# The order of the work behind unit 0's spectral return, with 14 instead of 21 feed-forward pieces quantized ahead of it

## The chip, the cores and the metric

The kernel runs on all 8 cores of one Trainium2 chip. Each core computes 4 of the 32 sequences with its own copy of every weight and table; the cores exchange nothing. The metric is the device time of the slowest core, in microseconds (us), as the median of several executions.

## The reference, cut to what matters

A tokenizer turns spherical coefficients into a field of 256 tokens with 512 features: a Legendre sum over 257 orders, and then an inverse real Fourier transform. One layer follows: a gated delta net (a recurrence over the tokens) and a feed-forward block whose weights are quantized to three values by groups of 128 inputs.

```
coeff = complex(xi[..., 0], xi[..., 1]) * sqrt_eig
h = irfft(einsum('nlm,mlk->nkm', coeff, pct), n=512, norm='forward')
...
q, k, v = silu(causal_dwconv(x @ w.T))          # 4 taps
S = S * exp(g_t); S = S + k_t (v_t - k_t S) * b_t; o_t = q_t S
h = h + (rmsnorm(o) * silu(gate)) @ o_proj_w.T
...
scale = mean(abs(w of one group of 128)) + 1e-5
wq = clip(round(w / scale), -1, 1) * scale
h = h + (silu(x @ wq_gate.T) * (x @ wq_up.T)) @ wq_down.T
```

## The kernel before

**The units.** The 256 tokens of a sequence are two blocks of 128, and the 4 sequences are two pairs. A unit is one block of one pair: units 0 and 1 are block 0, units 2 and 3 block 1 (the text counts them as block 1 and block 2 of the Legendre sums). Each unit goes through transform, norm, projections, delta net, output projection, second norm and feed-forward.

**The Legendre part.** For each of the two blocks of tokens 32 table steps run (the word `L`). A step takes one 1 MB table from HBM, loaded by SyncE into a ring of `T_RING = 3` buffers, and 32 small TensorE matmuls (line 238). A load waits until the buffer's former step has been summed (line 214 and 215). Every second step ScalarE copies a bank out (line 246) and SyncE or ScalarE stores it to an array `z` in HBM (line 256). When all 32 steps of a block are stored, ScalarE loads the orders of one unit back (line 811: word `z.0` for unit 0, `z.1` for unit 1), and the transform `dft0`, `dft1` (line 564) makes tokens of them. The first table of block 2 is not asked for until unit 0's orders are back:

```
for s in range(L_STEPS):
    if s == H_STEPS:
        sp.wait_ge(z_loaded[0], 16)
    lg.load(sp, s)
```

In `dft` for unit 0 TensorE also runs 16 and 26 matmuls whose results nobody reads (`rehearse`, line 548), while the last stores and the load are under way.

**The weights.** All weight pieces are 128 x 512 and 256 KB. GpSimd loads them into a ring of 4 (`w_raw`, line 1365, `load_piece`), each load behind the release of a buffer. A piece of the attention weights (word `a`, 20 of them) is split into two halves by ScalarE (line 819) and VectorE (line 1029). A feed-forward piece (word `m`, 33 of them and 2 more words, since the last part lags by `M_LAG = 2`) is quantized: ScalarE takes the sums of its absolute values (line 826), VectorE compares it (lines 1036 to 1043), GpSimd subtracts (line 1382), TensorE turns it with 4 matmuls (line 767), and ScalarE copies it out (line 836).

**The order.** A written table, `ORDER`, gives one sequence of words, and each of the engines runs the parts of the words that it has, in that sequence. A word never overtakes another on an engine; across engines only semaphores bind. The other words that the text needs: `nx`, `xt` norm and transposed tokens; `k0` to `v1` the projections (line 529, 24 matmuls each), with taps on VectorE (line 1160); `sk`, `sq`, `sv` the silu; `ss` squares (ScalarE, then GpSimd line 1316); `norm` their sums (line 620); `kk`, `qk` Gram matrices (line 642); `gk`, `gq` their scaling; `lb` masks on GpSimd (line 1330); `vt` transposes (line 660); `gate0`, `gate1` the gate (line 529, 12 matmuls each); `t0`, `ct`, `tct` the inversion of a triangular matrix; `F` one feed-forward slice, gate and up (line 735, 16 matmuls); `d` its down product (line 749, 6 matmuls); `E` ends the last slice's elementwise chain, whose last part is `hid_lo` on GpSimd (line 1359); a `d` waits for the `hid_lo` of its slice.

Of the kernel before, what the change touches and what calls it, by code (L numbers as in the profile page):

```python
# [56 lines left out]


ORDER = """
L m L L setup m L m L L L m L L m m m L m L L m m L L L m m m L L L L m L m m L L L L m L L m L a L L m m a m L a a L a L a a a  # L60
z.0 a dft0.0 a dft1.0 nx.0 L m a L xt.0 a L k0.0 ba.0 L k1.0 L a z.1 sk.0 bb.0 q0.0 q1.0 a L decay.0 sq.0 L v0.0 L v1.0 L ss.0 L a
sv.0 kk.0 L a vt.0 norm.0 gk.0 qk.0 L gate1.0 t0.0 gq.0 L ct1.0 L tct1.0 lb.0 a dft0.1 ct2.0 L a tct2.0 a dft1.1 ct3.0 L nx.1 L
cr.0 gate0.0 tct3.0 xt.1 ct4.0 L k0.1 tct4.0 ba.1 L k1.1 ct5.0 bb.1 q0.1 tct5.0 L q1.1 sk.1 sq.1 L L v0.1 ct6.0 L decay.1 tct6.0
cr.1 v1.1 w0.0 w1.0 L a oa.0 o.0 L ss.1 og.0 L qk.1 kk.1 ot.0 norm.1 gq.1 L lb.1 gk.1 m L sv.1 h0.0 L L t0.1 h1.0 ln.0 m L vt.1
ct1.1 L ny.0 gate0.1 tct1.1 yt.0 ct2.1 z.2 m gate1.1 tct2.1 m dft0.2 dft1.2 ct3.1 tct3.1 F nx.2 ct4.1 tct4.1 xt.2 F ct5.1 ba.2
k0.2 k1.2 sk.2 tct5.1 bb.2 q0.2 q1.2 ct6.1 decay.2 tct6.1 v0.2 F v1.2 w0.1 w1.1 m o.1 kk.2 sq.2 oa.1 qk.2 sv.2 og.1 ss.2 m d
norm.2 z.3 gq.2 gk.2 gate0.2 F m lb.2 dft0.3 d ot.1 m vt.2 r.2 h0.1 d t0.2 m h1.1 ct1.2 F tct1.2 ln.1 dft1.3 gate1.2 ct2.2 F
tct2.2 nx.3 F d ct3.2 xt.3 F tct3.2 d m ba.3 k0.3 bb.3 ct4.2 m k1.3 tct4.2 q0.3 q1.3 d decay.3 v0.3 ct5.2 sk.3 d tct5.2 F sq.3
ny.1 ct6.2 v1.3 tct6.2 d m F w0.2 w1.2 m ss.3 sv.3 F o.2 oa.2 kk.3 lb.3 qk.3 norm.3 d gate1.3 gk.3 og.2 gq.3 ot.2 yt.1 gate0.3 F
h0.2 d t0.3 F d F h1.2 ct1.3 F vt.3 tct1.3 d ct2.3 F ln.2 d tct2.3 F d ny.2 ct3.3 d F tct3.3 d F d F ct4.3 d F tct4.3 F yt.2 ct5.3  # L70
d r.3 tct5.3 F d ct6.3 F d tct6.3 d w1.3 w0.3 F o.3 oa.3 og.3 F d d ot.3 F h0.3 F d F h1.3 d ln.3 F ny.3 d F d F d F yt.3 d d F F
d d F d F d F d F F d d F F d F d d F d E d d
"""


# [1380 lines left out]
```

## Time and profile before

| | |
|---|---|
| time, median of 3 runs | 577.09 us (577.05 to 581.24) |
| the profiled execution's own time | 577.53 us |
| its span, on the slowest core (core 1) | 575.6 us |
| spans of the 8 cores | 567.1 to 575.6 us |
| busy: PE / DVE / ACT / POOL | 477.9 / 332.3 / 295.5 / 232.5 us |
| moved by DMA | 91.80 MB |

PE is TensorE, DVE is VectorE, ACT is ScalarE, POOL is GpSimd and SP is SyncE; PEld is the weight load of TensorE. The profile shows one execution on its slowest core. Its time stands 0.44 us above the median of the runs, and 1.9 us above its span.

### The profile page before, as it was taken

To read this page: it belongs to the slowest core of one execution; us is meant where nothing else is said; L and a number is where in the kernel's file an instruction comes from. 1 tells how busy PE (TensorE), PEld (TensorE's weight loads), DVE (VectorE), ACT (ScalarE), POOL (GpSimd) and SP (SyncE) were. 2 spreads that over 40 slices of the span, in tenths; PEclk is the share of its full clock that TensorE was granted. 3 is DMA by queue.
4 is the path that set the end of the run, shared out by engine and by line. 5 is a ranking of instruction groups with operands and counts; after the bars stand their busy time and mean duration, and the time that the engine had idled before them with its cause. 6 is when DMAs were issued, how large, how long until landed. Compare 5 with 4: busy or idle time off the path is not lost.

```text
span 575.6 us, 12574 instructions; the slowest of 8 cores (567.1 to 575.6 us)
## 1 busy us (share of the span) xinstructions
PE 477.9 (83%) x4830; PEld 358.2 (62%) x4830; DVE 332.3 (58%) x855; ACT 295.5 (51%) x821; POOL 232.5 (40%) x310
## 2 busy tenths in 40 slices
PE   0336566564879699999899999999999999999996
PEld 0225444443468587877578876688776777566672
DVE  0423532225357525565476988889835676578674
ACT  1025443235237533476356766576735666556773
POOL 2122541224220342007442177662354555366664
PEclk9965555556979899999898999999999999999999
DMA  8999999998699989689420011100000100000101
GB/s 226 335 333 342 329 336 334 331 335 277 205 326 328 323 308 318 236 302 310 171 76 1 2 38 56 38 2 0 2 2 1 38 1 1 37 2 1 37 2 38
DMA packets 19900, 91.80 MB, mean 159 GB/s; under 512 B 3776, under 2 KB 6208, under 8 KB 11520
## 3 DMA queue, kind: packets, MB, share of 16 engines
q1 hardware_dynamic: 14640, 74.73, 39.0%
q0 software_dynamic: 4240, 13.90, 7.1%
q10 hardware_dynamic: 960, 2.36, 1.4%
q8 instruction: 39, 0.64, 0.4%
q14 instruction: 21, 0.17, 0.1%
HBM read 86.78 MB, written 4.19 MB: 158 GB/s over the span
## 4 chain that ended last, share of the span: by engine, by line
PE 51%; DMA 21%; DVE 11%; ACT 5%; issue 4%; POOL 4%; SPq 2%; ACTq 0%; DVEq 0%; POOLq 0%
DMA table<-in_table 20%; PE bank L529 12%; PE bank L735 10%; PE bank L238 8%; PE bank L749 6%; PE bank L642 2%; PE bank L574 2%; DVE ch_k L1160 2%; PE bank L564 2%; PE bank L687 1%; DVE acc_u L1256 1%; SPq L256 1%; PE bank L675 1%; POOL acc_u L1354 1%; DVE ch_v L1160 1%
## 5 line engine op out<-in xcount | busy, mean ns | idle before, releaser
L238 PE MATMUL bank<-table,x_scaled 128*32 128x128 f32 x2048 | 95.6, 343 | 57.8 <-DMA table<-in_table 41.6
L238 PEld LDWEIGHTS bank<-table,x_scaled 128*32 128x32 f32 x2048 | 73.4, 136 | 73.8 <-issue 72.0
L1365 POOL DMA_DIRECT2D w_raw<-in_w_all x49 | 27.4, 559 | 149.4 <-DVE w_below L1043 99.6
L1354 POOL TENSOR_TENSOR acc_g<-acc_g 128x256 f32<-128x256 f32 x44 | 37.1, 843 | 64.1 <-DVE acc_g L1256 63.9
L735 PE MATMUL bank<-yt_hi,w_ternary 128*128 128x256 f16 x264 | 60.1, 274 | 0.9 <-DVE ch_v L1160 0.8
L735 PE MATMUL bank<-yt_lo,w_ternary 128*128 128x256 f16 x264 | 60.0, 274 | 0.0
L246 ACT ACTIVATE z_stage<-bank 128x512 f32<-128x512 f32 x32 | 19.1, 596 | 74.8 <-PE bank L238 74.7
L1256 DVE SCALAR_TENSOR_TENSOR acc_g<-bank,w_scale,acc_g 128x256 f32<-128x256 f32 x88 | 38.4, 478 | 32.6 <-ACT acc_g L957 32.6
L529 PE MATMUL bank<-xt_hi,wa_hi 128*128 128x256 f16 x192 | 52.4, 273 | 0.0
L529 PE MATMUL bank<-xt_hi,wa_lo 128*128 128x256 f16 x192 | 52.3, 273 | 0.0
L529 PE MATMUL bank<-xt_lo,wa_hi 128*128 128x256 f16 x192 | 52.3, 273 | 0.0
L1036 DVE TENSOR_SCALAR w_scale<-w_sum 128x4 f32<-128x4 f32 x33 | 9.7, 295 | 70.8 <-ACT w_above L826 70.5
L957 ACT ACTIVATE acc_g<-bank,w_scale 128x256 f32<-128x256 f32 x88 | 36.9, 471 | 23.6 <-PE bank L735 23.1
L1382 POOL TENSOR_TENSOR w_above<-w_above,w_below 128x512 f16<-128x512 f16 x33 | 38.5, 1168 | 17.4 <-DVE w_below L1043 16.7
L826 ACT ACTIVATE w_above<-w_raw 128x128 f16<-128x128 f32 x132 | 38.8, 299 | 11.6 <-DMA w_raw<-in_w_all 11.6
L1256 DVE SCALAR_TENSOR_TENSOR acc_u<-bank,w_scale,acc_u 128x256 f32<-128x256 f32 x88 | 38.3, 476 | 4.8 <-ACT acc_u L957 4.6
L957 ACT ACTIVATE acc_u<-bank,w_scale 128x256 f32<-128x256 f32 x88 | 36.9, 475 | 8.1 <-POOL hid_lo L1359 7.5
L1354 POOL TENSOR_TENSOR acc_u<-acc_u 128x256 f32<-128x256 f32 x44 | 32.8, 746 | 18.0 <-DVE acc_u L1256 17.9
L1359 POOL TENSOR_TENSOR hid_lo<-acc_u,hid_hi 128x256 f16<-128x256 f32 x44 | 30.2, 687 | 0.8 <-ACT hid_hi L968 0.8
L735 PEld LDWEIGHTS bank<-yt_hi,w_ternary 128*128 128x128 f16 x264 | 26.6, 101 | 6.2 <-DVE ch_v L1160 1.1
L1043 DVE SCALAR_TENSOR_TENSOR w_below<-w_raw,w_half 128x512 f16<-128x512 f32 x33 | 29.2, 884 | 0.0
L735 PEld LDWEIGHTS bank<-yt_lo,w_ternary 128*128 128x128 f16 x264 | 26.0, 98 | 5.1 <-issue 0.7
(212 smaller groups left out, 1166.1 us busy)
## 6 DMA issues: line engine op xcount, KB each, us to landing
table<-in_table SPq DMA_DIRECT2D x64, 1024.0 KB, 9.3
w_raw<-in_w_all POOLq DMA_DIRECT2D x53, 256.0 KB, 7.3
x_in<-in_x SPq DMA_DIRECT2D x1, 2056.0 KB, 12.2
out<-h SPq DMA_DIRECT2D x8, 256.0 KB, 2.1
z<-z_stage SPq DMA_DIRECT2D x112, 16.0 KB
z_tok<-z ACTq DMA_DIRECT2D x3, 512.0 KB, 4.7
dft_sb<-in_dft SPq DMA_DIRECT2D x1, 512.0 KB, 22.3
w_tok<-z ACTq DMA_DIRECT2D x1, 512.0 KB, 9.3
```

What stands on the lines that cost most here:

```text
L238: mm = self.nc.tensor.matmul(out, flat[:, j, m * R:m * R + GROUP], table[:, i, j, :], start=(j == 0 and m > 0), stop=(j == J - 1), tile_po ...
L529: mm = nc.tensor.matmul(out_ap, lhs[a](c), rhs[b](c), start=n == 0, stop=n == 3 * chunks - 1)
L735: mm = nc.tensor.matmul(bank(job, r)[:, sl(at * T, T)], wt[:, n, sl(c * P, P)], y[:, c, :], start=not last, stop=last)
L749: mm = nc.tensor.matmul(bank(job, r)[:, :], a[:, (r * FC + f) % FFN_RING, sl(j * P, P)], b, start=(f == 0 and n == 0), stop=(f == FC - 1 a ...
L826: ins = nc.scalar.activation(above[at][:, sl(c * P, P)], raw_of("m", i)[:, sl(c * P, P)], ACT.Abs, accum_out=w_sum[:, at, c:c + 1])
L957: ins = nc.scalar.activation(acc[kind][:, f_at(f, r) % 2, c, :], bank(job, r)[:, sl(c * T, T)], ACT.Copy, scale=group_scale(f, kind, c))
L1043: nc.vector.scalar_tensor_tensor(by_group(below[i % BELOW_RING][:, :]), w, -1.0, half, ALU.mult, ALU.is_gt).then_inc(compared, 1)
L1256: ins = nc.vector.scalar_tensor_tensor(part, bank(job, r)[:, sl(c * T, T)], group_scale(f, kind, 2 + c), part, ALU.mult, ALU.add)
L1354: nc.gpsimd.tensor_tensor(first, first, second, ALU.add).then_inc(sems[f"{kind}_sum"], 1)
L1359: nc.gpsimd.tensor_tensor(t["hid_lo"][:, at, :], acc["u"][:, f_at(f, r) % 2, 0, :], t["hid_hi"][:, at, :], ALU.subtract).then_inc(sems["hi ...
L1365: pool.dma_start(raw_of(kind, i), w_all[A_PIECES + i if kind == "m" else i]).then_inc(raw_loaded[n % RAW_RING], 16)
L1382: nc.gpsimd.tensor_tensor(tern, tern, below[i % BELOW_RING][:, :], ALU.subtract).then_inc(tern_set, 1)
```

## The change

Only the table `ORDER` changes. No instruction is added or taken away: the same words stand in another sequence, with the same counts.

```
@@ ORDER @@
-L m L L setup m L m L L L m L L m m m L m L L m m L L L m m m L L L L m L m m L L L L m L L m L a L L m m a m L a a L a L a a a
-z.0 a dft0.0 a dft1.0 nx.0 L m a L xt.0 a L k0.0 ba.0 L k1.0 L a z.1 sk.0 bb.0 q0.0 q1.0 a L decay.0 sq.0 L v0.0 L v1.0 L ss.0 L a
-sv.0 kk.0 L a vt.0 norm.0 gk.0 qk.0 L gate1.0 t0.0 gq.0 L ct1.0 L tct1.0 lb.0 a dft0.1 ct2.0 L a tct2.0 a dft1.1 ct3.0 L nx.1 L
+L m L L setup m L m L L L m L L m m m L m L L m m L L L m m m L L L L m L L L L L L L L a L L a L a a L a L a a a z.0 a dft0.0
+dft1.0 L L a nx.0 a xt.0 m k0.0 L a ba.0 a L k1.0 a L L bb.0 q0.0 q1.0 L sq.0 v0.0 L sk.0 decay.0 v1.0 kk.0 ss.0 m L a L a sv.0
+qk.0 norm.0 gk.0 m L z.1 vt.0 gate1.0 gq.0 t0.0 dft0.1 L lb.0 ct1.0 L tct1.0 a dft1.1 m L nx.1 ct2.0 L tct2.0 gate0.0 ct3.0 L
...
-d d F d F d F d F F d d F F d F d d F d E d d
+F d F d F d F d F d d F F d d F F E d d d d
```

Counted in words: ahead of `z.0` stand 32 `L`, 8 `a` and 21 `m` before, and 32 `L`, 8 `a` and 14 `m` now. At the 42nd `L` 15 `a` and 22 `m` are past before, and 15 `a` and 16 `m` now. At the 55th `L` both have 19 `a`, and 22 `m` before against 21 now; at the 64th both have 20 `a` and 24 `m`. `z.1` stands behind the 37th `L` before and behind the 43rd now; `dft0.1` behind the 46th before and the 43rd now. `kk.0` moves from behind the 42nd `L` to behind the 40th. The sequence of the later units changes too, by a few places for most words; `z.3` moves ahead of `norm.2`, for which its ScalarE part waits.

On TensorE, over the last 13 table steps of block 1 (16 matmul instructions a step), the difference reads:

```order
-L238 MATMUL bank<-table,x_scaled 32x128 x16
-L767 MATMUL bank<-ident,w_above 128x128 x8
-L238 MATMUL bank<-table,x_scaled 32x128 x64
-L767 MATMUL bank<-ident,w_above 128x128 x4
-L238 MATMUL bank<-table,x_scaled 32x128 x32
-L767 MATMUL bank<-ident,w_above 128x128 x4
-L238 MATMUL bank<-table,x_scaled 32x128 x48
-L767 MATMUL bank<-ident,w_above 128x128 x12
-L238 MATMUL bank<-table,x_scaled 32x128 x48
+L238 MATMUL bank<-table,x_scaled 32x128 x208
 L548 MATMUL bank<-masks 128x512 x42
```

The 28 transposes of seven pieces (x8, x4, x4, x12) leave this stretch, and 13 table steps stand in a row ahead of unit 0's transform.

On ScalarE, around the load of unit 1's orders (the DMA row `w_tok<-z`), before:

```order
L870 ACTIVATE ch_k<-bank,conv_w 128x256 x2
L819 ACTIVATE wa_hi<-w_raw 128x512
L811 DMA w_tok<-z 128x1024
L876 ACT_TABLE_LOAD
L876 ACTIVATE ch_k<-ch_k 128x4x256
```

and now:

```order
L876 ACTIVATE ch_v<-ch_v 128x4x256
L826 ACTIVATE w_above,w_sum<-w_raw 128x128 x4
L836 ACTIVATE w_ternary<-bank 128x512
L811 DMA w_tok<-z 128x1024
L914 ACTIVATE ch_v<-bank,small_pairs 128x4x128 x2
L902 ACTIVATE ch_q<-bank 128x2x256
L907 ACTIVATE inv<-bank 128x256
L844 ACTIVATE xn<-bank 128x256
```

The load moves from among the key projection's copies to behind the whole of q, k and v and behind a quantized piece; the copy of the transform that needs it (`xn<-bank`) now comes four ScalarE entries later.

## Rows read from the trace of the kernel before

**Rows 1.** Cores: span and mean granted TensorE clock.

```profile
core 1: 575.6 us, clock 0.893
core 4: 575.4 us, clock 0.905
```

**Rows 2.** Core 1 by stretch: length, busy us of each engine, clock, DMA.

```profile
20.00:145.00 125.00, 70.86 (x1113) 53.44 (x1114) 41.96 (x91) 46.06 (x203) 38.69 (x47) 0.58 0.97 325
175.00:200.00 25.00, 20.01 (x307) 16.45 (x305) 15.61 (x49) 16.95 (x29) 5.79 (x7) 0.97 1.00 325
200.00:230.00 30.00, 28.96 (x393) 23.61 (x391) 12.98 (x36) 11.14 (x22) 10.31 (x19) 0.97 0.96 314
230.00:260.00 30.00, 30.00 (x413) 24.54 (x409) 18.51 (x60) 17.46 (x32) 1.66 (x3) 1.00 0.74 262
400.00:520.00 120.00, 119.00 (x819) 84.97 (x818) 79.41 (x203) 71.50 (x176) 58.76 (x80) 1.00 0.03 10
```

**Rows 3.** DMA queues: packets, MB, share of the 16 engines' span.

```profile
q1 hardware_dynamic: 14640, 74.73, 39.0%
q0 software_dynamic: 4240, 13.90, 7.1%
```

**Rows 4.** TensorE timeline, steps 32, 33 and 42: start, length, wait.

```profile
140.70 1.93 PE L238 MATMUL bank<-table,x_scaled 128*32 128x128 f32 x32 [3.42 <-DMA table<-in_table]
...
160.34 0.27 PE L236 MATMUL bank<-table_last,x_scaled_last 128*32 128x128 f32 x1 [3.07 <-issue]
...
197.85 1.49 PE L238 MATMUL bank<-table,x_scaled 128*32 128x128 f32 x32 [3.26 <-DMA table<-in_table]
```

**Rows 5.** TensorE's waits, 145 to 270 us: total us, times, longest.

```profile
PE bank L238 <- DMA table<-in_table: 6.5, 3, 3.3
```

**Rows 6.** SyncE timeline: first table loads of block 2.

```profile
153.53 13.47 SPq L215 DMA_DIRECT2D table<-in_table  x5
```

**Rows 7.** TensorE timeline, from `vt.0` on.

```profile
203.46 1.09 PE L660 MATMUL bank<-cst,ch_v 128*128 128x128 f32 x8
...
205.20 2.03 PE L642 MATMUL bank<-ch_q,ch_k 128*128 128x128 f32 x16
207.16 1.08 PE L238 MATMUL bank<-table,x_scaled 128*32 128x128 f32 x32
...
211.08 1.08 PE L238 MATMUL bank<-table,x_scaled 128*32 128x128 f32 x32
...
214.64 1.94 PE L564 MATMUL bank<-dft_sb,w_tok 128*128 128x256 f32 x8
216.42 0.55 PE L675 MATMUL bank<-inv,work 128*128 128x64 f32 x4
...
268.66 0.40 PE L767 MATMUL bank<-ident,w_above 128*128 128x128 f16 x4
268.98 1.08 PE L238 MATMUL bank<-table,x_scaled 128*32 128x128 f32 x32
...
275.81 1.08 PE L238 MATMUL bank<-table,x_scaled 128*32 128x128 f32 x32 [2.04 <-DMA table<-in_table]
```

**Rows 8.** The loads of orders from `z` (line 811), landing times over all four.

```profile
L811 ACTq DMA_DIRECT2D w_tok<-z x1: 350/350/350, 177.3 to 177.3; - x1
...
DMA to landing us min/median/max: 3.9/5.4/9.3
```

**Rows 9.** VectorE, one of a piece's four instructions: busy us, mean ns.

```profile
L1043 DVE SCALAR_TENSOR_TENSOR w_below<-w_raw,w_half 128x512 f16<-128x512 f32 x33 | 29.2, 884 | 0.0
```

**Rows 10.** TensorE timeline, its longest waits in the last 20 us.

```profile
563.01 0.39 PE L749 MATMUL bank<-wl_hi,hid_hi 128*128 128x512 f16 x1 [0.35 <-POOL hid_lo L1359]
569.44 0.39 PE L749 MATMUL bank<-wl_hi,hid_hi 128*128 128x512 f16 x1 [1.74 <-POOL hid_lo L1359]
```

**Rows 11.** The chain that ended last, over the last slice: start, us.

```profile
564.48 1.76 PE bank L735 x16
...
569.44 1.47 PE bank L749 x6
```

More of the change, by code:

```diff
@@ L59 @@
 ORDER = """
-L m L L setup m L m L L L m L L m m m L m L L m m L L L m m m L L L L m L m m L L L L m L L m L a L L m m a m L a a L a L a a a
-z.0 a dft0.0 a dft1.0 nx.0 L m a L xt.0 a L k0.0 ba.0 L k1.0 L a z.1 sk.0 bb.0 q0.0 q1.0 a L decay.0 sq.0 L v0.0 L v1.0 L ss.0 L a
-sv.0 kk.0 L a vt.0 norm.0 gk.0 qk.0 L gate1.0 t0.0 gq.0 L ct1.0 L tct1.0 lb.0 a dft0.1 ct2.0 L a tct2.0 a dft1.1 ct3.0 L nx.1 L
-cr.0 gate0.0 tct3.0 xt.1 ct4.0 L k0.1 tct4.0 ba.1 L k1.1 ct5.0 bb.1 q0.1 tct5.0 L q1.1 sk.1 sq.1 L L v0.1 ct6.0 L decay.1 tct6.0
@@ L64 @@
[L64 to L71, printed above, removed]
@@ L72 @@
-d d F d F d F d F F d d F F d F d d F d E d d
+L m L L setup m L m L L L m L L m m m L m L L m m L L L m m m L L L L m L L L L L L L L a L L a L a a L a L a a a z.0 a dft0.0
+dft1.0 L L a nx.0 a xt.0 m k0.0 L a ba.0 a L k1.0 a L L bb.0 q0.0 q1.0 L sq.0 v0.0 L sk.0 decay.0 v1.0 kk.0 ss.0 m L a L a sv.0
+qk.0 norm.0 gk.0 m L z.1 vt.0 gate1.0 gq.0 t0.0 dft0.1 L lb.0 ct1.0 L tct1.0 a dft1.1 m L nx.1 ct2.0 L tct2.0 gate0.0 ct3.0 L
+tct3.0 xt.1 ct4.0 m L tct4.0 k0.1 ct5.0 L ba.1 L k1.1 cr.0 a sk.1 q0.1 m L L q1.1 tct5.0 L a sq.1 v0.1 ct6.0 m L tct6.0 L bb.1
@@ new lines @@
+v1.1 w0.0 w1.0 oa.0 og.0 ss.1 o.0 L m L kk.1 sv.1 L a ot.0 decay.1 lb.1 qk.1 norm.1 gq.1 cr.1 gk.1 L L m h0.0 L t0.1 h1.0 m ct1.1
+vt.1 L L ln.0 ny.0 gate0.1 tct1.1 yt.0 ct2.1 z.2 m gate1.1 m tct2.1 dft0.2 dft1.2 ct3.1 tct3.1 nx.2 F ct4.1 tct4.1 xt.2 F ct5.1
+ba.2 k0.2 k1.2 sk.2 bb.2 tct5.1 q0.2 q1.2 ct6.1 decay.2 tct6.1 v0.2 F v1.2 w0.1 w1.1 m oa.1 o.1 sq.2 ss.2 m z.3 og.1 d kk.2 sv.2
+qk.2 norm.2 gq.2 gate0.2 lb.2 gk.2 ot.1 m F dft0.3 d m r.2 vt.2 h0.1 d t0.2 m h1.1 ct1.2 ln.1 F tct1.2 dft1.3 gate1.2 ct2.2 F nx.3
@@ new lines @@
+tct2.2 F d ct3.2 xt.3 F tct3.2 ba.3 k0.3 k1.3 bb.3 ct4.2 m d m tct4.2 q0.3 q1.3 decay.3 v0.3 d ct5.2 sk.3 d tct5.2 F ct6.2 v1.3
+sq.3 tct6.2 m d F w0.2 ny.1 w1.2 ss.3 m o.2 oa.2 sv.3 kk.3 norm.3 lb.3 qk.3 gk.3 og.2 gq.3 F vt.3 ot.2 d yt.1 gate0.3 F h0.2 d
+t0.3 d ct1.3 F tct1.3 h1.2 F gate1.3 d ct2.3 ln.2 F tct2.3 F d F d ct3.3 F tct3.3 d F ny.2 d ct4.3 d F F tct4.3 d F yt.2 ct5.3 d
+r.3 F tct5.3 d F ct6.3 d tct6.3 d F w1.3 w0.3 F oa.3 d o.3 og.3 d F d ot.3 F h0.3 F d F h1.3 ln.3 d F d ny.3 F d F yt.3 d d F d F
```

## The prediction, made before the changed kernel ran

> **What bounds the kernel now.** I read the spans of the cores first, then the busy time by stretch, and then TensorE's timeline for its waits. The stretches [rows 2] show three regimes. Up to 145 us the DMA engines are 97% busy at 325 GB/s while TensorE works 70.9 of 125 us: the tables and weight pieces set the pace, and the last table step of block 1 starts at 140.70 after 3.42 us of waiting for its table [rows 4]. From 153.53, when SyncE may ask for block 2's tables [rows 6], to step 42 at 197.85 the tables still bound it: TensorE waits 3.07 us at step 33 [rows 4] and 6.5 us in three more waits, the last of them the 3.26 at step 42 [rows 4, 5], 9.6 us in all. (The 3.07 is labelled issue, but it stands right behind the first request for tables, so I read it as the first table's landing.) From 200 on TensorE is 28.96 of 30 us, 30.00 of 30 and later 119 of 120 us busy, while the DMA share falls to 0.74 and then 0.03 [rows 2]. So bytes count up to 198 us, and TensorE's work counts from there.
>
> The cores differ by 8.5 us in span; the metric follows cores like 1 and 4 [rows 1], whose waits for tables after the return are the longest.
>
> **Part 1: seven pieces fewer ahead of the return, a gain.** Nothing but DMA bounds that stage, so a piece costs there what its packets occupy. The weight queue q0 holds 7.1% of 575.6 us for its 53 pieces [rows 3], 40.9 / 53 = 0.77 us a piece. Seven pieces: **-5.4 us** at the return of unit 0's orders. By bytes over the stretch's rate it is the same: 7 x 0.262 MB / 325 GB/s = 5.6 us. The 3% in which the DMA engines were idle allow up to 3.7 us more if the quantization held up some table steps; the small side is 4.5 us, if 13 table steps in a row run the three-buffer ring a little below the rate. I take 5.4. The same way a table costs 39.0% x 575.6 / 74.73 = 3.00 us per MB, 3.15 us each.
>
> **Part 2: the same up to step 42, and where the seven pieces go.** Up to the 42nd step the changed order has consumed one piece more since the return than before (9 against 8, by the counts in the section on the change), +0.8 us, and unit 1's orders (0.5 MB, 1.6 us by the rate of q1) are not loaded yet, -1.6 us. Step 42 should start at 197.85 - 5.4 + 0.8 - 1.6 = 191.6. `kk.0` (2.0 us of TensorE at the rate of `qk.0` [rows 7]) and two pieces' transposes now stand ahead of it, inside the 9.6 us of waits, so they cost nothing.
>
> **Part 3: unit 1's transform, the new wait.** On TensorE now follow, with lengths from the starts in [rows 7]: step 42 (1.0), `qk.0` (2.0), `norm.0` and `vt.0` (1.7, 203.46 to 205.20), a piece (0.3), step 43 (1.0), `gate1.0` and `t0.0` (2.9, from the end of the step at 207.16 to 211.08): 8.9 us, so TensorE stands at `dft0.1` at 200.5. `z.1` is issued by ScalarE only behind the copy-out of the piece (about 0.6 us), which stands behind step 42, `qk.0`, `norm.0` and the transposes: at 191.6 + 4.1 + 0.6 = about 196.3. Landing took 3.9 to 9.3 us [rows 8]; the 9.3 was this very load, issued at 177.3 among the table loads, and that is its surrounding again. I take 9.3: it lands at 205.6, TensorE stands 5.1 us, and `dft0.1` ends at 205.6 + 1.8 = 207.4. Queued behind this wait on TensorE is everything, step 44 first; the tables run on until all three buffers are full. VectorE's own chain (a piece's comparison and GpSimd's subtraction stand ahead of `lb.0` and `t0.0`) ends near 201, hidden by the same wait.
>
> Before, `dft0.1` ended at 216.42 [rows 7] with three more table steps and `ct1.0`, `tct1.0` done. By [rows 7] these are 1.0 (207.16) and 3.6 (211.08 to 214.64), 4.6 us. The changed kernel at the same amount of work: 207.4 + 4.6 = 212.0, so **-4.4 us**, with three of the seven pieces' transposes in it. The other four cost 268.98 - 268.66 = 0.32 us each [rows 7] where TensorE is the bound: **+1.3 us**. That leaves -3.1. With a landing of 3.9 to 5.4 us the wait is nearly gone and this sum is about -7.
>
> The Trainium skill, "DMA: Bandwidth & Descriptors", section "Anatomy of one DMA", puts a transfer at about 2 us plus its bytes over 436 GB/s; for 0.5 MB an estimate of 3.2 us, by which the wait at `dft0.1` would vanish. The same page, "Issuing engines are not separate DMA queues", says that transfers of all engines interleave on the same 16 DMA engines, which agrees with 9.3 us in table traffic and speaks for the longer wait.
>
> **Part 4: block 2's later steps.** The seven pieces' 5.4 us of DMA now fall mostly between steps 42 and 64. From 230 to 260 the DMA share is 0.74 [rows 2], so this stretch alone has 7.8 us free: no cost. Check by the floor: tables may be asked for from 148.1, 32 x 3.15 + 22 pieces x 0.77 + 1.6 + about 3 us of stores end at 270.5, while TensorE comes to its last step at about 280. One wait of 2.04 us for a table remains at 275.81 [rows 7], because steps stand close together; the new order may drop it or keep it: -2 to +2, taken as 0. VectorE has the most to do per moved piece: two instructions of at most 0.88 us [rows 9] and two of some 0.3, 2.4 us, or 17 us for the seven in a stretch of 100 us in which it was about half busy; hidden while TensorE has queued work.
>
> **Part 5: the later units.** TensorE idles about 1% there. The reordering cannot gain more than the 3 us that are idle between 285 and 520, and may lose some; `z.3` now makes ScalarE wait for `norm.2` while TensorE runs `kk.2` and `qk.2`, but TensorE's next words need nothing of ScalarE that is late by more than a copy. 0, from -1 to +3.
>
> **Part 6: the tail, a gain.** The last `d` waits 1.74 us for the last slice's `hid_lo`, since only one other `d` of 1.47 us stands between: from the last `F`'s end at 566.24 to 569.44 its chain takes 3.2 us [rows 10, 11]. Now three `d`, 4.4 us, stand there. **-1.7 us**; two pairs `F F` close together may return part of it: 0 to -1.7.
>
> **Sum.** -3.1 + 0 + 0 - 1.7 = -4.8 us. Against the profiled execution's 577.53 it is 572.7, against the median, which is 0.44 us less, **572.3 us**, -0.8%. A change under 1% (5.8 us) can hardly be told from none here.
>
> **Rivals.**
> A. *Quick landing.* If `z.1` lands in 4 to 5.4 us, or the first stage gives back its 3% as well, the sum goes to -8 to -10: **568.5 us**. For it: three of four loads of orders were that quick. Against it: the one in table traffic wasn't.
> B. *The gain is eaten after the return.* Tables stay the bound: cores return 5.4 us sooner, but the pieces' loads come in a cluster around steps 41 to 50, in a stretch with 96 to 100% DMA share [rows 2], and the stalled TensorE at `dft0.1` fills the ring and stops the table queue. Each us that the ring stands full is paid again. With 4 us so lost, and no gain in the tail: **577 us**.
> C. *Slower: unit 1 starves.* `z.1` sits on ScalarE behind a piece whose copy needs TensorE, which needs GpSimd's square sums, and TensorE can't pass `dft0.1`. If the load lands later than about 208.7, the 3.1 us are gone; with the tail's gain, later than 210.4. That is a landing of 14 us, or square sums late by 5 us behind the two pieces on GpSimd. Landing in 9.3 us and with sums late by 14 us the kernel takes about **581 us** (572.3 plus the 9 us of the 14 that the forecast's own wait of 5.1 doesn't cover). Against it: the sums' chain needs only `q` and `k`, done before step 40.
> D. *The order does nothing it says.* The counts ahead of `z.0` are in the order of the instructions, so this can only be if the first stage isn't bound by bytes; the 3.42 us wait for the last table speaks against it. It would give 577 too, and is in B.
>
> **Numbers.** Forecast, -2.5 to -7 (570 to 574.5 us): 0.50. A: 0.24. B: 0.19. C: 0.07. The border of 1% (571.3 us) cuts the forecast's own range: about a third of it lies under. Faster by over 1%: 0.24 + 0.16 = 0.40; within 1%: 0.55; slower by over 1%: 0.05. The range reaches half into A and over most of B: 567 to 578.5 us.
>
> **What would show it.** In the changed profile: unit 0's transform starts at about 148 instead of 153.56; step 42 at about 191.6; a wait of TensorE for `w_tok<-z` of about 5 us at `dft0.1`, which ends near 207; the last table step at about 280 to 281 instead of 284; the wait of 1.74 us before the last `d` gone. The return at the same time would mean that part 1 is wrong; waits for tables behind step 50 would mean B; TensorE waiting for GpSimd at `norm.0` or for a late `z.1` would mean C.

## The result and the profile after

The changed kernel takes 587.5 us in the median of 4 runs (585.64 to 598.75) against 577.07 us: ratio 1.0144, 95% interval 1.0099 to 1.0188. By that ratio it is slower by 8.3 us, where 4.8 us less was predicted. In some executions of any of these kernels cores of one die take some per cent longer (cores 0 and 1 in the profiled one here, of 598.75 us); they count in the medians given in us, but not in the ratios, so that experiment 4 below has a median of 587.76 us with three of them and 585.23 us without.

Core 7, on the other die, is read here. Its span is only 1.8 us longer than before (574.9 us), so its rows show where the time goes and not the whole of the loss; for that the first experiment below is read in medians over all cores, with the same order up to `z.2`.

First the spans of the cores, then core 7 by stretch (length; busy us of PE, PEld, DVE, ACT and POOL; clock; DMA share; GB/s), to be read against [rows 2].

```profile
core 5: 584.6 us, clock 0.889
...
core 7: 576.7 us, clock 0.899
```

```profile
20.00:145.00 125.00, 73.42 (x1106) 53.50 (x1107) 31.52 (x66) 36.49 (x144) 28.91 (x37) 0.58 0.95 317
175.00:200.00 25.00, 22.41 (x314) 19.33 (x312) 20.59 (x56) 18.07 (x42) 8.74 (x11) 1.00 0.86 303
200.00:230.00 30.00, 23.89 (x292) 17.64 (x291) 15.66 (x31) 10.17 (x34) 9.15 (x13) 0.89 0.77 254
230.00:260.00 30.00, 29.30 (x432) 24.59 (x432) 22.62 (x67) 19.55 (x50) 7.59 (x13) 1.00 0.90 312
400.00:520.00 120.00, 119.01 (x816) 84.38 (x815) 79.84 (x199) 72.25 (x178) 60.61 (x82) 1.00 0.03 10
```

The stretch from 200 to 230 is the new one: TensorE works 23.89 us there instead of 28.96, at a clock of 0.89 instead of 0.97, and the DMA share falls to 0.77, which fits a ring of tables that nobody empties while TensorE stands. VectorE is busy for 20.59 of 25 us just ahead of it (15.61 before). From 400 on nothing differs.

SyncE's first table loads of block 2 on core 7, the answer to [rows 6]:

```profile
146.40 10.84 SPq L215 DMA_DIRECT2D table<-in_table  x5
```

TensorE's waits on core 7 from 143 to 270 us (total, times, longest), against [rows 5]:

```profile
PE bank L651 <- DVE inv L1208: 5.0, 1, 5.0
PE bank L238 <- DMA table<-in_table: 2.9, 3, 1.3
PE bank L574 <- DVE xn L1076: 2.9, 1, 2.9
PE bank L660 <- DVE nt L1200: 2.1, 1, 2.1
```

The waits for tables have shrunk from 6.5 to 2.9 us; waits for VectorE have taken their place. TensorE's timeline on core 7 around the place where before stood [rows 7]:

```profile
191.54 2.05 PE L642 MATMUL bank<-ch_q,ch_k 128*128 128x128 f32 x16
194.12 0.60 PE L620 MATMUL bank<-cst,z_tok 128*128 128x1 f32 x4 [0.53 <-POOL z_tok L1318]
...
199.11 0.66 PE L660 MATMUL bank<-cst,ch_v 128*128 128x128 f32 x4 [2.06 <-DVE nt L1200]
...
207.32 0.69 PE L651 MATMUL bank<-cst,inv 128*128 128x128 f32 x2 [4.96 <-DVE inv L1208]
207.80 3.62 PE L564 MATMUL bank<-dft_sb,w_tok 128*128 128x256 f32 x8
211.35 1.15 PE L238 MATMUL bank<-table,x_scaled 128*32 128x128 f32 x32
```

`norm.0` (L620) is where it was forecast; `t0.0` (L651) comes 13.2 us later. Before, on core 1, it was 6.4 us (204.39 to 210.77). The wait of 4.96 us is not for unit 1's orders but for `inv`, a VectorE instruction. And the transform behind the idle time runs in 3.62 us, before in 1.94 [rows 7]: behind the idle time the granted clock is at its lower level (0.50, that is 1.2 instead of 2.4 GHz), as this stretch of core 7 shows:

```profile
207.80:211.40 3.60, 3.60 (x13) 2.41 (x16) 0.00 (x0) 0.39 (x1) 0.00 (x0) 0.50 0.07 20
```

Who made `inv` late? VectorE's timeline and GpSimd's, same core, same time:

```profile
191.99 1.30 DVE L1036 TENSOR_SCALAR w_scale<-w_sum 128x4 f32<-128x4 f32 x1 [0.56 <-ACT w_above L826]
...
193.39 1.22 DVE L1040 TENSOR_TENSOR w_above<-w_raw,w_half 128x512 f16<-128x512 f32 x1
194.53 0.68 DVE L1043 SCALAR_TENSOR_TENSOR w_below<-w_raw,w_half 128x512 f16<-128x512 f32 x1
195.14 2.70 DVE L1029 SCALAR_TENSOR_TENSOR wa_lo<-w_raw,wa_hi 128x512 f16<-128x512 f32 x2
...
203.26 4.00 DVE L1208 TENSOR_TENSOR inv<-cst,work 128x256 f32<-128x256 f32 x1 [2.21 <-POOL work L1330]
```

```profile
201.45 1.16 POOL L1382 TENSOR_TENSOR w_above<-w_above,w_below 128x512 f16<-128x512 f16 x1
202.56 2.54 POOL L1330 TENSOR_TENSOR work<-nt,masks 128x256 f32<-128x256 f32 x4
205.07 1.91 POOL L1330 TENSOR_TENSOR w_tok<-nt,masks 128x256 f32<-128x256 f32 x3
```

Two things show. First, the chain `norm.0`, VectorE's `nt`, GpSimd's masks (L1330), VectorE's `inv` is now threaded through two pieces: their comparisons (L1036 to L1043) and a split attention piece (L1029) stand ahead of `nt` on VectorE, and the subtraction (L1382, 1.16 us) stands directly ahead of the first mask on GpSimd. Second, `inv` needs the first mask alone, but GpSimd runs all seven back to back from 202.56 to 206.98, and VectorE's instruction ends at 207.26: 4.00 us, on all eight cores. In the trace of before it takes 0.88 us on all eight, and there GpSimd runs the same seven masks in a row too (core 1):

```profile
207.47 0.88 DVE L1208 TENSOR_TENSOR inv<-cst,work 128x256 f32<-128x256 f32 x1 [0.78 <-POOL work L1330]
```

```profile
206.76 2.74 POOL L1330 TENSOR_TENSOR work<-nt,masks 128x256 f32<-128x256 f32 x4 [0.42 <-DVE nt L1200]
209.47 1.92 POOL L1330 TENSOR_TENSOR w_tok<-nt,masks 128x256 f32<-128x256 f32 x3
```

So the row of masks alone doesn't make the 4.00 us. What differs is how GpSimd comes to the first mask: before it had stood 0.42 us for `nt`, now it comes straight from the subtraction. The fourth experiment tests the hold itself by making GpSimd pause.

The load of unit 1's orders, against [rows 8], and TensorE's last waits, against [rows 10] (core 7):

```profile
L811 ACTq DMA_DIRECT2D w_tok<-z x1: 349/349/349, 195.5 to 195.5; - x1
...
DMA to landing us min/median/max: 3.9/4.8/10.3
```

```profile
567.28 0.39 PE L749 MATMUL bank<-wl_hi,hid_hi 128*128 128x512 f16 x1 [0.18 <-POOL hid_lo L1359]
570.49 0.39 PE L749 MATMUL bank<-wl_hi,hid_hi 128*128 128x512 f16 x1 [1.74 <-POOL hid_lo L1359]
```

### The profile page after: what moved, and what is told of

It reads as the page before. It is cut to its first block, busy times and chain, and to the rows that moved or that the text cites. A ratio compares the mean times of both kernels' runs of the same rounds, so it can differ in the third digit from the quotient of the medians.

```text
span 596.9 us, 12574 instructions; the slowest of 8 cores (575.4 to 596.9 us)
## 1 busy us (share of the span) xinstructions
PE 500.9 (84%) x4830; PEld 374.2 (63%) x4830; DVE 342.0 (57%) x855; ACT 294.5 (49%) x821; POOL 232.0 (39%) x310
## 4 chain that ended last, share of the span: by engine, by line
PE 58%; DMA 18%; DVE 10%; ACT 6%; issue 5%; POOL 2%; SPq 0%; ACTq 0%; DVEq 0%
DMA table<-in_table 15%; PE bank L529 14%; PE bank L735 10%; PE bank L238 10%; PE bank L749 6%; PE bank L642 3%; DMA w_tok<-z 2%; PE bank L564 2%; PE bank L687 2%; PE bank L675 2%; PE bank L574 2%; DVE ch_k L1160 1%; DVE ch_q L1160 1%; PE bank L685 1%; PE bank L695 1%
## 5 line engine op out<-in xcount | busy, mean ns | idle before, releaser
L238 PE MATMUL bank<-table,x_scaled 128*32 128x128 f32 x2048 | 101.1, 360 | 49.2 <-DMA table<-in_table 28.8
L238 PEld LDWEIGHTS bank<-table,x_scaled 128*32 128x32 f32 x2048 | 78.4, 143 | 66.6 <-issue 64.6
L1354 POOL TENSOR_TENSOR acc_g<-acc_g 128x256 f32<-128x256 f32 x44 | 37.4, 851 | 60.3 <-DVE acc_g L1256 60.0
L529 PE MATMUL bank<-xt_hi,wa_hi 128*128 128x256 f16 x192 | 55.8, 291 | 0.2 <-issue 0.2
L529 PE MATMUL bank<-xt_hi,wa_lo 128*128 128x256 f16 x192 | 55.8, 291 | 0.0
L529 PE MATMUL bank<-xt_lo,wa_hi 128*128 128x256 f16 x192 | 55.8, 291 | 0.0
L1256 DVE SCALAR_TENSOR_TENSOR acc_g<-bank,w_scale,acc_g 128x256 f32<-128x256 f32 x88 | 38.4, 478 | 23.6 <-ACT acc_g L957 23.6
L1382 POOL TENSOR_TENSOR w_above<-w_above,w_below 128x512 f16<-128x512 f16 x33 | 38.3, 1160 | 21.2 <-DVE w_below L1043 20.5
L1029 DVE SCALAR_TENSOR_TENSOR wa_lo<-w_raw,wa_hi 128x512 f16<-128x512 f32 x16 | 11.9, 776 | 52.0 <-ACT wa_hi L819 51.8
L1036 DVE TENSOR_SCALAR w_scale<-w_sum 128x4 f32<-128x4 f32 x33 | 8.0, 241 | 47.2 <-ACT w_above L826 47.0
L735 PEld LDWEIGHTS bank<-yt_lo,w_ternary 128*128 128x128 f16 x264 | 26.1, 99 | 5.3 <-issue 0.6
## 6 DMA issues: line engine op xcount, KB each, us to landing
x_in<-in_x SPq DMA_DIRECT2D x1, 2056.0 KB, 11.9
w_tok<-z ACTq DMA_DIRECT2D x1, 512.0 KB, 13.6
```

What stands on the lines that cost most here:

```text
L238: mm = self.nc.tensor.matmul(out, flat[:, j, m * R:m * R + GROUP], table[:, i, j, :], start=(j == 0 and m > 0), stop=(j == J - 1), tile_po ...
L529: mm = nc.tensor.matmul(out_ap, lhs[a](c), rhs[b](c), start=n == 0, stop=n == 3 * chunks - 1)
L735: mm = nc.tensor.matmul(bank(job, r)[:, sl(at * T, T)], wt[:, n, sl(c * P, P)], y[:, c, :], start=not last, stop=last)
L1256: ins = nc.vector.scalar_tensor_tensor(part, bank(job, r)[:, sl(c * T, T)], group_scale(f, kind, 2 + c), part, ALU.mult, ALU.add)
L1354: nc.gpsimd.tensor_tensor(first, first, second, ALU.add).then_inc(sems[f"{kind}_sum"], 1)
L1382: nc.gpsimd.tensor_tensor(tern, tern, below[i % BELOW_RING][:, :], ALU.subtract).then_inc(tern_set, 1)
```

## The experiments

Each was run several times against the kernel before on the same chip (578.2 to 578.7 us there). Words of the order are quoted; what a diff doesn't show is unchanged. The first two halve the change at `z.2`.

**1. The changed order up to `z.2` only.** Ahead of `z.2` the changed table, behind it the one of before.

> The changed order up to the word z.2 (where both orders have run exactly the same words), the old order behind it. Theory 'chain' (the loss lies between kk.0 and t0.0 of unit 0, on the path square sums, norm.0, gk.0, lb.0, first subtraction of the inversion, into which two quantized pieces were put): as slow as the changed kernel, ratio to before about 1.013, 584 to 588 us. Rival 'later units' (the new order of units 2 and 3 costs it, with z.3 ahead of norm.2 and the denser F at the end): ratio about 1.00 or the forecast's 0.99.

Measured: 587.97 us, ratio 1.0161 (1.0121 to 1.0201).

**2. The changed order behind `z.2` only.**

> The old order up to z.2 and the changed order behind it: 21 pieces ahead of the return again. Theory 'chain': ratio 0.997 to 1.00 (the tail gains up to 1.7 us, the later order loses up to that), 574 to 578 us. Rival 'later units': ratio 1.01, 583 us or more.

Measured: 578.44 us, ratio 0.9995 (0.9977 to 1.0013). So the whole loss is made ahead of `z.2`, and the reordering of the later units and of the tail does nothing. The table divides the span by TensorE's milestones, in medians over the eight cores (us; in brackets TensorE's idle time), for these and later runs:

| kernel | to `dft0.0` | to `kk.0` | to `t0.0` | to `norm.1` | to `dft0.2` | to the end |
|---|---|---|---|---|---|---|
| before | 153.5 | 44.6 (9.4) | 11.9 (0.0) | 55.6 (1.0) | 26.8 (2.4) | 280.0 |
| 1, changed up to `z.2` | 148.4 | 40.7 (6.9) | 19.8 (7.5) | 64.1 (3.2) | 25.9 (3.0) | 281.7 |
| 4, GpSimd pauses | 148.0 | 41.0 (7.0) | 16.7 (3.8) | 65.0 (4.7) | 26.1 | 280.3 |
| 5, order alone | 153.8 | 41.4 (7.5) | 13.7 (1.5) | 60.3 (2.9) | 24.9 (2.2) | 280.3 |
| 7, late pieces alone | 147.9 | 42.6 (7.4) | 11.1 (0.0) | 65.8 (6.6) | 26.8 (1.6) | 280.7 |
| 9, pieces behind `z.2` | 147.6 | 42.2 (7.9) | 11.1 (0.0) | 57.0 (1.8) | 26.7 (2.3) | 303.6 |
| 14, four late pieces | 151.0 | 42.4 (8.7) | 11.1 (0.0) | 59.0 (2.6) | 26.7 (2.6) | 280.0 |

The return gives 5.1 us and the way to `kk.0` 3.9 (partly since words moved behind it); then the way to `t0.0` costs 7.9 and the way to `norm.1` 8.5.

**3. Two pieces off unit 0's chain.**

```
-ss.0 m L a L a sv.0 qk.0 norm.0 gk.0 m L z.1 ... L tct1.0 a dft1.1 m L nx.1 ct2.0 L tct2.0
+ss.0 L a L a sv.0 qk.0 norm.0 gk.0 L z.1 ... L tct1.0 m a dft1.1 m L nx.1 ct2.0 m L tct2.0
```

> The changed order with two m words moved: the one behind ss.0 and the one behind gk.0 go behind tct1.0 and ct2.0. Theory 'chain': on VectorE 2.1 us of each piece and on GpSimd 1.8 us of each leave the path between v1.0's taps and t0.0, so t0.0 comes 4 to 7 us earlier and TensorE's wait of 5 us for the subtraction is mostly gone; ratio to before 0.998 to 1.003, 576 to 579 us. Rival 'late z.1' (the load of unit 1's orders, issued at 195 and landing at 206, is what TensorE waits for anyway): t0.0 comes earlier but dft0.1 waits for w_tok, ratio stays within 2 us of the changed kernel's 1.0144. Rival 'later units': stays too.

Measured: 585.55 us, ratio 1.0116 (1.0085 to 1.0147). From `kk.0` to `t0.0` 6 us came back (19.8 to 13.9), and 3 of them were lost again up to `norm.1` (67.0), where the two pieces now stand. `inv` takes 0.88 us again on all eight cores, so the 6 us are the pieces' work and the hold together.

**4. GpSimd pauses for `inv`.** The changed kernel; behind the first mask of unit 0 GpSimd waits until VectorE has done `inv`.

```
             for lv in range(LEVELS):
                 nc.gpsimd.tensor_tensor(ct(lv, u), diag(nt), ...
+                if u == 0 and lv == 0:
+                    after(pool, "s0", u)
```

> The changed order, and GpSimd waits, for unit 0 alone, after the first of its seven mask products until VectorE's first subtraction of the inversion (4.00 us in the changed kernel's trace, 0.88 before) is done. If that subtraction is held by GpSimd's tensor instructions (both read SBUF) it takes about 0.4 us and t0.0 comes 3 us earlier: time 2 to 3 us less than the changed kernel, ratio about 1.008. If it is slow for another reason (waiting for data, for an earlier VectorE instruction) it stays near 4 us and the time stays.

Measured: 587.76 us, ratio 1.0127 (1.009 to 1.0163). VectorE's, GpSimd's and TensorE's timeline on its core 7:

```profile
201.19 0.42 DVE L1208 TENSOR_TENSOR inv<-cst,work 128x256 f32<-128x256 f32 x1 [2.21 <-POOL work L1330]
```

```profile
200.49 0.67 POOL L1330 TENSOR_TENSOR work<-nt,masks 128x256 f32<-128x256 f32 x1
201.70 1.92 POOL L1330 TENSOR_TENSOR work<-nt,masks 128x256 f32<-128x256 f32 x3 [0.54 <-DVE inv L1208]
```

```profile
201.67 0.44 PE L651 MATMUL bank<-cst,inv 128*128 128x128 f32 x2 [1.39 <-DVE inv L1208]
204.96 3.23 PE L564 MATMUL bank<-dft_sb,w_tok 128*128 128x256 f32 x8 [2.85 <-DMA w_tok<-z]
```

The instruction takes 0.42 us on all eight cores when GpSimd is still, and 4.00 without the pause: that GpSimd's masks hold it is shown. But what it costs is small: `t0.0` comes earlier, and TensorE then waits 2.85 us for unit 1's orders, the wait that was predicted, hidden until now behind the other one. The end moved by less than the intervals can tell.

**5. The order alone.** The changed order with all 21 pieces ahead of `z.0` again.

> The changed order behind z.0, but with all 21 pieces ahead of it again, as before: the reordering alone. Returns at 153.5 like before. If the seven pieces in the block 2 steps are the cause, TensorE's wait at t0.0 falls from 5 us to under 2 (two pieces of 2.1 us each on VectorE and 1.8 each on GpSimd are gone from the path) and the time is near before's, ratio 0.995 to 1.005. If the reordering itself is (the subtraction stands behind gq.0 and is held by GpSimd, z.1 is late), TensorE still waits 3 us or more between kk.0 and dft0.1 and the 5.3 us of the earlier return are missing too: ratio 1.01 or more.

Measured: 583.63 us, ratio 1.0100 (1.0067 to 1.0133). The new sequence by itself, with no piece moved, costs 5.8 us. TensorE waits for `w_tok<-z` 1.8 us in the mean of the cores and for GpSimd's square sums 1.6 us; in before neither is over 0.2. Not every core loses as much: the median core of an execution takes 2.7 us longer (575.2 us against 572.5 in before), the slowest, which is the metric, 5.8 us (581.7 against 575.9).

**6. Pieces alone, at the changed kernel's steps.** The order of before with 14 pieces ahead and seven behind steps 40, 42, 45, 48, 51, 54 and 57; `lb.0`, unit 0's masks, moved ahead of `qk.0`, as in 7, 10 and 12 to 15 too.

> The old order, with 14 pieces ahead of z.0, and the seven put behind the same table steps as in the changed order (40, 42, 45, 48, 51, 54 and 57); lb.0 is moved ahead of qk.0, which only GpSimd sees. The piece move alone. The return comes 5.3 us earlier, 2.2 us of transposes are added. If the pieces' place on the path is the cause: TensorE waits 2 to 6 us before t0.0, ratio 1.000 to 1.008. If the reordering is the cause: ratio 0.993 to 0.997.

Measured: 581.53 us, ratio 1.0058 (1.0039 to 1.0076). GpSimd comes to the masks without a pause on all eight cores, and `inv` takes 4.00 us on six of them and 0.88 us on two.

**7. Pieces alone, late.** As 6, but with the pieces behind unit 0's `t0`:

```
-L ct1.0 L tct1.0 a dft0.1 ... a dft1.1 ct3.0 L ... gate0.0 tct3.0 ... tct4.0 ba.1
+L ct1.0 L tct1.0 m a dft0.1 ... a dft1.1 m ct3.0 L ... gate0.0 m tct3.0 ... tct4.0 m ba.1
-... tct5.0 L ... cr.1 v1.1 ... og.0 L
+... tct5.0 m L ... cr.1 m v1.1 ... og.0 m L
```

> As the run before it, but the seven pieces go behind tct1.0, dft1.1, gate0.0, tct4.0, tct5.0, cr.1 and og.0, so none stands between the projections and t0.0. Theory 'chain': the earlier return is kept, -5.3 us and less table traffic up to step 42, +2.2 us of transposes: ratio 0.991 to 0.996, 573 to 576 us, the fastest of all. If instead an idle TensorE or the tables eat the gain wherever the pieces stand: ratio 0.998 to 1.005.

Measured: 581.4 us, ratio 1.0059 (1.0038 to 1.0080): a miss of both numbers. Here every piece is off unit 0's chain up to `t0.0` (11.1 us, no idle time), and the 5.3 us are lost all the same: from `t0.0` to `norm.1` it takes 10.2 us more than before, 5.6 of them idle time of TensorE. TensorE's waits on its core 1 from 200 to 285, and VectorE's timeline ahead of the first:

```profile
PE bank L675 <- DVE inv L1215: 2.2, 1, 2.2
PE bank L620 <- POOL z_tok L1318: 1.9, 1, 1.9
PE bank L687 <- ACT c_t L919: 1.4, 1, 1.4
```

```profile
218.37 0.79 DVE L1036 TENSOR_SCALAR w_scale<-w_sum 128x4 f32<-128x4 f32 x1 [0.59 <-ACT w_above L826]
...
219.26 0.70 DVE L1040 TENSOR_TENSOR w_above<-w_raw,w_half 128x512 f16<-128x512 f32 x1
219.88 0.77 DVE L1043 SCALAR_TENSOR_TENSOR w_below<-w_raw,w_half 128x512 f16<-128x512 f32 x1
220.57 0.47 DVE L1215 TENSOR_TENSOR inv<-inv,bank 128x128 f32<-128x128 f32 x2
```

The inversion's step (L1215) stands behind a piece that itself waited for ScalarE's sums; TensorE starts its `inv` matmul at 221.10 after 2.18 us (2.2 us in the mean of the eight cores, none in before), and from there to 227 its granted clock is at the lower level, 0.50. Each level of `ct` and `tct` is such a round trip TensorE, VectorE or ScalarE, TensorE, and here a piece in between lengthens one of them by 2.2 us. Besides the idle time, the 28 transposes are 2.2 of the 10.2 us (at the 0.32 us for four of [rows 7]).

**8. Experiment 3 with `z.1` ahead of `bb.0`.**

> The changed order with the two pieces off the path, as in the third run, and z.1 ahead of bb.0, where unit 1's orders land long before dft0.1. In the third run TensorE waited 2.2 us on average for them. Theory 'chain, then z.1': 2 us less than the third run, ratio 1.006 to 1.010. If table traffic takes back what the wait gives (the load of 0.5 MB comes among the tables): ratio as in the third run, 1.0116.

Measured: 583.07 us, ratio 1.0091 (1.0058 to 1.0125). Against experiment 3 the intervals overlap, although TensorE's wait for `w_tok<-z`, 2.2 us there in the mean of the cores, is gone.

**9. The seven pieces behind `z.2`.** The order of before with 14 pieces ahead and the seven behind `dft0.2`, `tct3.1`, `xt.2`, `k1.2`, `tct5.1`, `ct6.1` and `v1.2`.

> The order of before, but only 14 pieces ahead of unit 0's orders, and the seven others behind the load of unit 2's orders, among unit 2's transform, projections and the first slices; the stretch from unit 0's return to unit 2's load has no word more or less than before. Theory (the 5.3 us of the earlier return are lost because seven pieces cost 8 to 10 us among block 2's steps, in TensorE's, VectorE's and GpSimd's time): the return at 148, unit 2's transform about 5 us earlier than before, and the pieces then cost at least their 28 transposes (2.2 us) in the later stretch: 572 to 577, ratio 0.990 to 0.999. Rival (an earlier return gives nothing whatever stands behind it, since block 2's tables or the chain through units 0 and 1 set when unit 2 starts): unit 2's transform at the same time as before, and 579 to 582, ratio 1.002 to 1.006.

Measured: 596.01 us, ratio 1.0296 (1.0261 to 1.0330). The theory holds up to unit 2, which starts 7.8 us earlier than before (284.6 against 292.4 us, the sums of the table): the earlier return is worth its 5.9 us in full. The other 1.9 us aren't explained: between the return and unit 2 no transpose is left out, and most of it lies ahead of `kk.0` (42.2 us against 44.6, with 1.5 us less idle time). Then the pieces cost 23.6 us, 13.1 of them idle time of TensorE (22.7 us against 9.6). Core 1 of this kernel by stretch, and the corresponding one of before:

```profile
290.00:320.00 30.00, 22.64 (x191) 19.39 (x189) 24.37 (x58) 18.24 (x57) 10.44 (x13) 0.82 0.10 27
320.00:350.00 30.00, 23.88 (x166) 19.34 (x166) 27.53 (x63) 19.79 (x59) 17.98 (x20) 0.89 0.09 28
```

```profile
298.00:328.00 30.00, 28.25 (x259) 25.26 (x258) 24.14 (x73) 19.25 (x40) 6.82 (x9) 0.94 0.01 2
328.00:358.00 30.00, 29.91 (x192) 21.41 (x191) 25.16 (x59) 21.06 (x65) 21.08 (x25) 1.00 0.14 45
```

VectorE was busy for 49.3 of 60 us there before any piece was added. With them TensorE falls from 58.2 to 46.5 us, at clocks of 0.82 and 0.89 instead of 0.94 and 1.00. Its longest waits are there for VectorE (3.5 us at L629, 3.0 at L675, 2.5 at L574 on core 1, of which before has 0.8 at L574 and 0.3 at L675). No run left the pieces' work on one engine out here, so that VectorE is the cause is read from these waits and not shown as it is for the late pieces by 12 and 13.

**10. Only `lb.0` moved,** as in 6 and 7.

> The order of before with one word moved: the masks of unit 0 stand directly behind the scaling of its keys (as the two kernels with seven late pieces needed it), and nothing else. Theory: the move is harmless, 577 to 579, ratio 0.998 to 1.002, so what those two kernels lost is the pieces'. Rival: the masks on GpSimd hold up VectorE or TensorE here too, and this word carries their loss: 580 to 582, ratio 1.004 to 1.008.

Measured: 579.84 us, ratio 1.0003 (0.9974 to 1.0032). The loss of 6 and 7 is the pieces'.

**11. Changed order, seven pieces behind `z.2`.**

> The changed order, with 14 pieces ahead of unit 0's orders and seven others behind the load of unit 2's orders: the changed kernel without its pieces among block 2's steps. The order alone with 21 pieces ahead took 583.6 (ratio 1.010). Theory (the three parts add: order +5.8, return -5.3, pieces at their new place +2 to +4): 579 to 583, ratio 1.003 to 1.009. Rival (the new order's loss is one of tables that come too late for it, and goes when the return is earlier): 573 to 577, ratio 0.992 to 0.999.

Measured: 594.44 us, ratio 1.0281 (1.0241 to 1.0321): both theories missed, because their price for the pieces (2 to 4 us) was as wrong as in 9.

**12 and 13. Which part of a late piece costs.** Experiment 7 with work left out for pieces 14 to 20: in 12 GpSimd's subtraction, in 13 VectorE's two comparisons as well.

```
-            nc.gpsimd.tensor_tensor(tern, tern, below[...], ALU.subtract).then_inc(tern_set, 1)
+            if 14 <= i < 21:
+                pool.sem_inc(tern_set, 1)
+            else:
+                nc.gpsimd.tensor_tensor(tern, tern, below[...], ALU.subtract).then_inc(tern_set, 1)
```

> The kernel with seven late pieces in the order of before (e7_pieces_late, ratio 1.0059), with GpSimd's subtraction left out for those seven pieces, so their weights come out wrong; all else of them stays. Theory GpSimd (its subtractions hold VectorE and delay its own square sums, for which TensorE waits 1.9 us at the norm of unit 1): most of the idle time that the late pieces add, 5 of the 10 us, goes: 575 to 577.5, ratio 0.994 to 0.998. Theory VectorE and ScalarE (their own 2.4 and 1.6 us a piece stand in the chains of the inversion): less than 1.5 us goes, 580 to 582, ratio 1.003 to 1.006. The 2.2 us of transposes stay either way.

> The kernel before this one with VectorE's two comparisons of the seven late pieces left out too (wrong weights again); ScalarE's sums, TensorE's transposes, the copies and the loads stay. Theory VectorE: against the kernel without the subtraction alone another 3 to 5 us go, since the waits of 2.2 us for the inversion's VectorE step and of 1.4 us behind it vanish: ratio 0.992 to 0.996. Theory GpSimd: nothing more, within 0.2%. If both leave 1.003 or more, the price is TensorE's and ScalarE's (transposes, sums, copies) or the clock's.

Measured: 12: 579.36 us, ratio 1.0029 (1.0005 to 1.0052); 13: 575.73 us, ratio 0.9952 (0.9931 to 0.9973). From 7 to 12 it is 1.7 us with overlapping intervals, from 12 to 13 another 4.5 us with separate ones. So VectorE's comparisons are the larger price, and without VectorE's and GpSimd's part, which leaves the weights of seven pieces wrong, the kernel is 0.5% faster than before. The wait of 2.2 us for L1215 is 0.8 in 13, and from `t0.0` to `norm.1` it takes 60.0 us instead of 65.8.

**14. Four late pieces instead of seven.** 17 ahead, four behind `tct1.0`, `tct4.0`, `tct5.0` and `og.0`.

> The order of before with 17 pieces ahead of the return and four late ones (masks of unit 0 moved as in the kernel with seven). If each late piece costs the same (10 us for seven, against 0.77 given back), four lose 4/7 of 3.4 us: 580, ratio 1.0034. If the price grows with their number (the stretch has some slack, used up by the first few), four cost no more than they give back: 576.5 to 578.5, ratio 0.997 to 1.0005.

Measured: 577.4 us, ratio 0.9983 (0.9961 to 1.0004). Four cost no more than they give back (3.1 us at 0.77 a piece); whether it beats the kernel before isn't shown. It has the lowest time of the runs with all their work.

**15. Two pieces the other way.** The order of before with the two pieces behind `z.2` moved to `tct5.0` and `og.0`.

> The order of before with 21 pieces ahead, and two of the pieces behind unit 2's load moved the other way, to late steps of block 2. Seven more behind that load cost about 23 us, 3.3 us each; among the steps about 1.4 us. By these means two pieces would gain 3.8 us: 573 to 575.5, ratio 0.991 to 0.996. Rival (the 3.3 us are the price of crowding, and the first pieces there are free): the two cost 1 to 3 us in their new place and give nothing back: 579 to 581, ratio 1.002 to 1.005.

Measured: 580.92 us, ratio 1.0049 (1.0029 to 1.0068). Nothing came back where they had stood: from `norm.1` to `dft0.2` it takes 27.1 us (26.8 before), and 280.0 to the end in both. So, as far as these medians tell, the two had cost nothing behind `z.2`, and the 2.8 us are their price among the steps.

## Why the prediction was wrong

*Part 1, the return: right.* -5.4 predicted; the medians of the cores went from 153.5 to 148.2 us, and experiment 9 shows that it arrives in full at unit 2 if nothing is put in between.

*Part 2: nearly right.* `norm.0` on core 7 at 194.12, `z.1` issued at 195.5, on core 1 at 197.9 (196.3 predicted). Its count was off by one: ahead of the 42nd step stand 14 `a` before, not 15, so 9 pieces against 7, which by its own price adds another 0.8 us. And core 1 isn't the one that waits longest on the way to `kk.0`, as was read: it stands idle 9.6 us there, cores 3, 4 and 7 11.2 to 12.2. `kk.0` and the transposes did hide in the waits for tables, which fell to 2.9 us [rows 5].

*Part 3 failed in one sentence:* "VectorE's own chain (...) ends near 201, hidden by the same wait". The load of unit 1's orders behaved nearly as forecast (10.3 us to landing on core 7, 9.3 taken; 7.7 to 13.6 over the eight cores). The estimate of 3.2 us that the prediction worked out from the Trainium skill, "DMA: Bandwidth & Descriptors", section "Anatomy of one DMA", does not fit it; the page gives that sum for transfers issued by GpSimd, and ScalarE issues this one. But the other chain ended at 207.3, not 201. I had counted the pieces' work and none of its waiting: the two pieces sit at the two narrowest places of the chain from `norm.0` to `t0.0`, and GpSimd's masks hold `inv` up (experiment 4). TensorE stood 7.5 us between `kk.0` and `t0.0`, not 5.1, and behind it ran at the lower clock, for which the sum had no term: `dft0.1` ended at 211.4 instead of 207.4, 2.2 us of it from the later start and 1.8 from the transform's 3.62 us.

*Part 4 failed, and it is the larger size:* 2.4 us of VectorE a piece, "hidden while TensorE has queued work", was put at 0. It costs about 9 us: experiment 7 lost 3.4 us net of the 5.3 of the return, with no piece ahead of `t0.0`. VectorE was half busy there by the averages [rows 2], but TensorE had too little work queued: between `ct` and `tct` it has a table step or two of 1 us, and a piece of 2.4 us on VectorE doesn't fit behind that. Of the nine, 4.5 are the comparisons (13 against 12), and 2.2 the transposes, for which 1.3 had been allowed; the rest isn't divided. Without the comparisons and the subtraction the seven late pieces give 2.8 us back (experiment 13), near the 3.1 that parts 1 to 4 came to.

*What neither part had:* the new sequence by itself costs 5.8 us (experiment 5). Its sum with the pieces' 3.4 is 9.2, against 8.3 measured. How the 5.8 divide is not settled: the late `z.1` and the square sums are in the waits, but moving `z.1` forward gave back 1.5 us by ratios whose intervals overlap (3 against 8), and half of it is in the slowest core and not in the median one.

*Part 5: right* (experiment 2). *Part 6 failed:* -1.7 expected, 0 found. The prediction had the wait at the last `d`, for the last slice. [rows 10] has it at the last but one: the last starts at 570.91, right behind. GpSimd's `hid_lo`, core 1 before and core 7 after:

```profile
565.50 0.67 POOL L1359 TENSOR_TENSOR hid_lo<-acc_u,hid_hi 128x256 f16<-128x256 f32 x1
568.71 0.67 POOL L1359 TENSOR_TENSOR hid_lo<-acc_u,hid_hi 128x256 f16<-128x256 f32 x1
570.19 0.67 POOL L1359 TENSOR_TENSOR hid_lo<-acc_u,hid_hi 128x256 f16<-128x256 f32 x1 [0.81 <-ACT hid_hi L968]
```

```profile
566.55 0.68 POOL L1359 TENSOR_TENSOR hid_lo<-acc_u,hid_hi 128x256 f16<-128x256 f32 x1
569.77 0.67 POOL L1359 TENSOR_TENSOR hid_lo<-acc_u,hid_hi 128x256 f16<-128x256 f32 x1
571.25 0.67 POOL L1359 TENSOR_TENSOR hid_lo<-acc_u,hid_hi 128x256 f16<-128x256 f32 x1 [0.81 <-ACT hid_hi L968]
```

In both kernels they come 3.2 and then 1.5 us apart, and each of the last three `d` starts within 0.1 us of the end of its own (now at 567.28, 570.49 and 571.97). The chain of the slices sets the end, and another `d` in front of it shortens nothing.

*The rivals.* C had the sign, a place near the right one and 581 us, at a chance of 0.07, but as its causes a late landing of 14 us or late square sums; TensorE waited 0.53 us for those at `norm.0`. B said that the gain is eaten after the return, which it is, but by waits for tables, and those became shorter (6.5 to 2.9 us). The chance of slower by over 1% was put at 0.05, since both of the chains that broke had been costed at nothing: one was taken to hide behind the wait for unit 1's orders, the other behind VectorE's average share of busy time.

## What to carry to other kernels

Work moved out of a stage bound by bytes is paid for in the stage that takes it, and there the price is not the engine's idle share but where it lands between two ends of a chain that another engine waits for: look in the stretch for round trips and the work that covers them, and put nothing longer than that cover in between. The same seven pieces cost 5 to 6 us in the DMA-bound stage, about 9 among the table steps, and about 23 where VectorE was 82% busy. Move few first, since four cost no more than they gave back and seven did.

## What the runs showed of the hardware

GpSimd can hold up a VectorE instruction over several of its own. `inv<-cst,work` took 0.42 us when GpSimd was made to wait (experiment 4), and 4.00 us in the changed kernel, about from the end of the first to the end of the last of GpSimd's seven masks. But beside the same seven masks it took 0.88 us in the kernel before. Over the profiled executions of the 17 kernels it is one or the other: 0.88 us on all 104 cores on which GpSimd had stood for about 0.4 us ahead of the first mask, and, without the pause of experiment 4, 4.00 us on 22 and 0.88 us on 2 of the 24 on which it had not. So the 4.00 us came only where GpSimd went into the masks straight from other work; why, no run shows. The Trainium skill, "SBUF — State Buffer", section "Who interferes with whom", states that a VectorE instruction with two SBUF inputs contends with a GpSimd instruction that reads SBUF, because its second input comes through a read interface that both share. By that rule the trace agrees: masks and `inv` both read SBUF, and they do hold each other up. The 4.00 us show that the hold can last over six instructions of the other engine.
